# Norms moved within VectorE's batch, second expert weights read in place, one bank of scores

## The edit

Three things change. In VectorE's program for a batch, the two norms of slot q = 1 (for the attention's and the quantised block's input) go ahead of the residual add and its statistics, and the norm of slot q = 2 goes behind the gate's index search and the context's statistics. The second product of a tile reads the resident array eW2 with an address that TensorE works out from a register, so the copy into w2_now is gone, and TensorE loads each tile's expert number. The scores use one bank in all slots, and the bank that is freed takes the attention product, so that this no longer shares one with the V jobs.

```diff
--- before.py
+++ after.py
@@ -218,7 +218,6 @@
         assert taken[0] <= half_G
         taken[0] = half_G
         hbT = part(4 * FFC * 128).rearrange("p (i c s) -> p i c s", i=4, c=FFC)
-        w2_now = part(4 * FFC * D).rearrange("p (i c d) -> p i c d", i=4, c=FFC)
         ye = part(4 * D).rearrange("p (i d) -> p i d", i=4)
         wv = attnT[:, :, :, :].rearrange("p a c s -> p a (c s)")
         prep_flat = attnT[:, :, :, :].rearrange("p a c s -> p (a c s)")
@@ -266,8 +265,8 @@
 
         bank = [ctx.enter_context(nc.psum_tensor(f"bank{i}", [128, 512], F32)) for i in range(8)]
         SC0, PT, SC1, YH, GC, VO, T1, T2 = bank
-        SC = (SC0, SC1)
-        AT = VO[:, 256:512]
+        SC = (SC0, SC0)
+        AT = SC1[:, 0:256]
         POS = T2[:, 128:128 + E]
         COUNT = GC[:, 0:E]
         XT_BANK, H_BANK, Y_BANK = (SC0, PT), (SC1, GC), (VO, YH)
@@ -394,7 +393,7 @@
 
         counts = {e.engine: e.alloc_register(f"count_{i}") for i, e in enumerate((nc.vector, nc.gpsimd))}
         experts = {e.engine: [e.alloc_register(f"expert_{i}_{j}") for j in range(8)]
-                   for i, e in enumerate((nc.vector,))}
+                   for i, e in enumerate((nc.vector, nc.tensor))}
         block = ctx.enter_context(nc.Block())
 
 
@@ -749,9 +748,14 @@
 
             def tile(i, j, n=TILES):
                 if valid(i, n):
+                    if i == FULL:
+                        pe.wait_ge(m["tiles_known"], 2)
+                    expert(pe, i, i)
                     pe.wait_ge(m["xT_in"], i + 1)
                     pe.wait_ge(m["w1_in"], i + 1)
                     need(pe, m["hbT_in"], i - 1)
+                    if i == 0:
+                        pe.wait_ge(m["oT_ready"], 4 * B)
                     for c in range(FFC):
                         mm = pe.matmul(H_BANK[j % 2][:, 128 * c:128 * c + 128], w1_now[:, j % 4, 128 * c:128 * c + 128],
                                        xtT[:, j % 2, :], start=True, stop=True)
@@ -760,14 +764,12 @@
                     transpose_rows(i + 2, j + 2)
                 if valid(i - 2, n):
                     pe.wait_ge(m["hbT_in"], i - 1)
-                    pe.wait_ge(m["w2_in"], i - 1)
+                    e = expert_before(pe, i, 2)
                     need(pe, m["ye_in"], i - 3)
-                    if i == 2:
-                        pe.wait_ge(m["oT_ready"], 4 * B)
                     if i == 3:
                         pe.wait_ge(m["y_taken"], B)
                     for c in range(FFC):
-                        mm = pe.matmul(Y_BANK[j % 2][:, 0:D], hbT[:, (j + 2) % 4, c, :], w2_now[:, (j + 2) % 4, c, :], start=(c == 0), stop=(c == FFC - 1))
+                        mm = pe.matmul(Y_BANK[j % 2][:, 0:D], hbT[:, (j + 2) % 4, c, :], eW2[:, e, c, :], start=(c == 0), stop=(c == FFC - 1))
                     mm.then_inc(m["y_out"], 1)
 
             def first_rows():
@@ -776,6 +778,7 @@
                 pe.wait_ge(m["pT_ready"], 4 * B)
                 pe.wait_ge(m["V_ready"], V_JOBS)
                 pe.wait_ge(m["tiles_known"], 1)
+                pe.wait_ge(ld["moe"], 16 * (3 + E))
                 transpose_rows(0, 0)
                 transpose_rows(1, 1)
 
@@ -804,7 +807,7 @@
                     need(pe, m["hT_ready"], b + 1)
                     if s == 16:
                         pe.wait_ge(main_ready, 2)
-                    need(pe, m["exp_ready"], s - 1)
+                    need(pe, m["exp_ready"], s)
                     pe.matmul(SC[s % 2][:, 0:QH * JN], hT[:, k % 2, :],
                               G[:, g % 2, k, QH * q:QH * q + QH, :].rearrange("p h j -> p (h j)"),
                               start=True, stop=True).then_inc(m["s_done"], 1)
@@ -832,7 +835,7 @@
                     bt, qt, kt = back(b, q, k, 3)
                     need(pe, m["pT_ready"], t + 1)
                     n, vb = v_of(bt, qt)
-                    need(pe, m["V_ready"], max(n, v_jobs(s - 1)))
+                    need(pe, m["V_ready"], n)
                     need(pe, m["oT_ready"], t)
                     for i in range(QH):
                         half_of = DH * (i % 2)
@@ -853,7 +856,6 @@
                     x = 3 * gv + cv
                     need(pe, m["cv_ready"], 4 * (x + 1))
                     need(pe, m["V_ready"], n)
-                    need(pe, m["oT_ready"], s - 3)
                     for c in range(CC):
                         mm = split3(VO[:, 0:QH * DH], ctxv_hi[:, x % 2, c, :], ctxv_lo[:, x % 2, c, :],
                                     wv_hi[:, c, QH * DH * qv:QH * DH * (qv + 1)], wv_lo[:, c, QH * DH * qv:QH * DH * (qv + 1)],
@@ -1054,7 +1056,6 @@
                     t = s - 3
                     bt, qt, kt = back(b, q, k, 3)
                     need(act, m["oT_done"], t + 1)
-                    need(act, m["V_done"], v_jobs(s))
                     need(act, m["y_done"], bt - 1)
                     act.activation(attnT[:, kt % 2, 2 * qt:2 * qt + 2, :].rearrange("p c s -> p (c s)"), AT, ACT.Copy)\
                         .then_inc(m["oT_ready"], 1)
@@ -1338,10 +1339,6 @@
                     dve.tensor_tensor(ye[:, (j + 1) % 4, :], Y_BANK[(j + 1) % 2][:, 0:D], b2r[:, e, :], ALU.add).then_inc(m["ye_in"], 1)
                 if valid(i + 2, n):
                     take_weight(i + 2)
-                if valid(i, n):
-                    e = expert_before(dve, i, 0)
-                    need(dve, m["y_out"], i - 3)
-                    dve.tensor_copy(w2_now[:, i % 4, :, :], eW2[:, e, :, :]).then_inc(m["w2_in"], 1)
                 if valid(i - 1, n):
                     dve.wait_ge(m["xT_out"], i)
                     need(dve, m[f"ye_st{(i - 1) % 4}"], 16 * ((i - 9) // 4 + 1))
@@ -1418,21 +1415,21 @@
                         moments(b - 2, raw2, mv2, raw_sem[2], m["st2"])
                 if q == 1:
                     tile_of(s, 1)
+                    if valid(b + 1):
+                        need(dve, m["rs1"], b + 2)
+                        need(dve, m["hT_done"], b + 1)
+                        norm_by(h1[:, :], x_res[:, b + 1, :], mv1, r1).then_inc(m["h1_ready"], 1)
+                    if valid(b - 2):
+                        need(dve, m["rs2"], b - 1)
+                        need(dve, m["xT_done"], b - 2)
+                        norm_by(h2[:, :], x_res[:, b - 2, :], mv2, r2).then_inc(m["c_h2"], 1)
                     if valid(b - 3):
                         need(dve, m["w2_done"], b - 2)
                         need(dve, m["c_conv"], 5 * (b - 2))
                         dve.scalar_tensor_tensor(x_res[:, b - 3, :], T1[:, 0:D], back3[:, (k + 1) % 2:(k + 1) % 2 + 1],
                                                  x_res[:, b - 3, :], ALU.mult, ALU.add).then_inc(m["x3_ready"], 1)
-                    if valid(b + 1):
-                        need(dve, m["rs1"], b + 2)
-                        need(dve, m["hT_done"], b + 1)
-                        norm_by(h1[:, :], x_res[:, b + 1, :], mv1, r1).then_inc(m["h1_ready"], 1)
                     if valid(b - 3):
                         stats(b - 3, x_res[:, b - 3, :], raw3, raw_sem[3], m["x3_ready"])
-                    if valid(b - 2):
-                        need(dve, m["rs2"], b - 1)
-                        need(dve, m["xT_done"], b - 2)
-                        norm_by(h2[:, :], x_res[:, b - 2, :], mv2, r2).then_inc(m["c_h2"], 1)
                     if valid(b - 3):
                         moments(b - 3, raw3, mv3, raw_sem[3], m["st3"])
                     if valid(b - 2):
@@ -1457,10 +1454,6 @@
                     if valid(b - 4):
                         apart(dve, m["gate_done"], b - 3)
                         dve.max(best[:, :], T2[:, 0:E]).then_inc(m["c_gate"], 1)
-                    if valid(b - 3):
-                        need(dve, m["rs3"], b - 2)
-                        need(dve, m["T3_done"], b - 3)
-                        norm_by(h3[:, :], x_res[:, b - 3, :], mv3, r3).then_inc(m["h3_ready"], 1)
                     if valid(b - 4):
                         apart(dve, m["c_gate"], 3 * (b - 4) + 1)
                         dve.max_index(best_at[:, :], best[:, :], T2[:, 0:E]).then_inc(m["gate_taken"], 1)
@@ -1471,6 +1464,10 @@
                     if valid(b - 4):
                         dve.wait_ge(m["gate_taken"], b - 3)
                         dve.tensor_copy(at_all[:, b - 4, :], best_at[:, 0:2]).then_inc(m["c_gate"], 1)
+                    if valid(b - 3):
+                        need(dve, m["rs3"], b - 2)
+                        need(dve, m["T3_done"], b - 3)
+                        norm_by(h3[:, :], x_res[:, b - 3, :], mv3, r3).then_inc(m["h3_ready"], 1)
                     if valid(b - 2):
                         need(dve, m["rsc"], b - 1)
                         need(dve, m["dep_done"], b - 2)
```

## The program it belongs to

```python
x = x + tanh(g_xattn[0]) * L0_xattn(layernorm(x), ctx)   # 16 heads of 64, 77 keys and one null key, then a layernorm
x = x + tanh(g_ffn[0]) * L0_ffn(layernorm(x))            # rows and weights quantised, conv of 3 taps, silu, width 512
x = x + tanh(g_xattn[1]) * L1_xattn(layernorm(x), ctx)   # norms, scan over the patches, gather, one 128x128 product
x = x + tanh(g_ffn[1]) * L1_ffn(layernorm(x))            # mixture of experts, 2 of 8 a token:

gate_logits = xs @ Wg
weights, sel = top_k(gate_logits, 2)
h = relu(einsum('td,edf->etf', xs, W1) + b1[:, None, :])     # W1 (8, 128, 512)
out_e = einsum('etf,efd->etd', h, W2) + b2[:, None, :]       # W2 (8, 512, 128)
out = einsum('tk,tkd->td', softmax(weights), out_e[sel, tok[:, None]])
```

## Baseline

| | |
|---|---|
| Median of three runs | 849.59 us |
| Profiled execution, its own time | 846.16 us |
| Its span in the trace | 843.4 us |
| TensorE matmul busy | 768.3 us (91%) |
| TensorE weight load busy | 662.9 us (79%) |
| VectorE busy | 616.7 us (73%) |
| ScalarE busy | 568.6 us (67%) |
| GpSimd busy | 426.8 us (51%) |
| Chain that ended last | PE 74%, DVE 15%, issue 5%, POOL 2%, ACT 2% |

### Profiler output for the unedited kernel

How to read it: one execution, slowest core, us unless ns; L and a number is a source line. 1 busy time by engine, 2 the same in 40 slices (tenths; PEclk the granted TensorE clock), 3 DMA queues, 4 the chain that set the end, 5 groups by cost and what they waited for, 6 DMA issues and landing times.

```text
span 843.4 us, 22660 instructions
## 1 busy us (share of the span) xinstructions
PE 768.3 (91%) x6036; PEld 662.9 (79%) x6036; DVE 616.7 (73%) x2464; ACT 568.6 (67%) x2236; POOL 426.8 (51%) x881
## 2 busy tenths in 40 slices
PE   6899999999999999999999999998887798979982
PEld 5888888888878888888888888886565588979981
DVE  2945778777877777777777777778787676666567
ACT  4587776777777677777777767776566356646650
POOL 3012245655555455555665555555455466735542
PEclk9899999999999999999999999999899899999996
DMA  5501000000000000000000000022601012322265
GB/s 194 145 22 38 10 8 16 16 15 19 16 21 16 19 16 16 15 16 15 16 18 16 15 11 16 12 59 64 161 12 30 19 47 58 87 76 74 72 207 156
DMA packets 44324, 39.20 MB, mean 46 GB/s; under 512 B 10737, under 2 KB 38123, under 8 KB 44123
## 3 DMA queue, kind: packets, MB, share of 16 engines
q1 hardware_dynamic: 34792, 24.12, 10.6%
q0 software_dynamic: 4320, 8.89, 3.2%
q10 hardware_dynamic: 5088, 4.76, 1.8%
HBM read 25.69 MB, written 12.06 MB: 45 GB/s over the span
## 4 chain that ended last, share of the span: by engine, by line
PE 74%; DVE 15%; issue 5%; POOL 2%; ACT 2%; DMA 1%; DVEq 1%; ACTq 1%; SPq 0%; POOLq 0%
PE bank L740 12%; PE bank L741 9%; PE bank L742 9%; PE bank L839 8%; PE bank L808 6%; PE bank L942 6%; PE bank L756 6%; PE bank L770 6%; PE bank L816 5%; DVE xq L1445 2%; DVE z L1444 1%; DVE raw_x L1218 1%; PE bank L829 1%; DVE x_res L1598 1%; DVE qs L1441 1%
## 5 line engine op out<-in xcount | busy, mean ns | idle before, releaser
L563 POOL TENSOR_SCALAR var_x<-mv_x 128x1 f32<-128x1 f32 x96 | 35.4, 369 | 254.6 <-DVE mv_x L1223 253.7
L1050 ACT ACTIVATE probs<-bank,neg_top 128x78 f32<-128x78 f32 x512 | 157.8, 323 | 7.1 <-DVE neg_top L1379 6.9
L1036 ACT ACTIVATE probsT<-bank 78x512 f32<-78x512 f32 x128 | 75.9, 593 | 83.7 <-PE bank L816 83.3
L1050 ACT ACTIVATION_READ_ACCUMULATOR probs<-bank,neg_top 128x1 f32 x512 | 105.1, 205 | 0.0
L570 POOL DMA_INDIRECT ye_d<-G,row_out x71 | 71.1, 1001 | 56.4 <-DVE G L1338 45.8
L808 PE MATMUL bank<-G,hT 128*128 128x312 f32 x256 | 92.0, 441 | 0.5 <-ACT G L1085 0.5
L740 PE MATMUL bank<-ctxT_hi,A_lo 128*128 128x308 f32 x256 | 86.9, 339 | 1.3 <-DVE ctxT_lo L1448 1.3
L839 PE MATMUL bank<-probsT,V 78*64 78x128 f32 x1024 | 84.7, 286 | 2.9 <-ACT V L1069 2.3
L1379 DVE TENSOR_REDUCE neg_top<-bank 128x4 f32<-128x312 f32 x128 | 59.6, 465 | 36.7 <-PE bank L808 36.5
L770 PE MATMUL bank<-G 128*128 128x128 f32 x568 | 75.8, 276 | 7.5 <-DVE G L1338 5.4
L816 PEld LDWEIGHTS bank<-ident,probs 128*78 128x78 f32 x512 | 57.7, 118 | 30.7 <-DVE probs L1390 4.4
(11 more groups left out here) (266 smaller groups left out, 2175.0 us busy)
## 6 DMA issues: line engine op xcount, KB each, us to landing
xt<-xe_d SPq DMA_DIRECT2D x71, 64.5 KB, 2.1
patch<-ctx SPq DMA_DIRECT2D x34, 77.0 KB
rows<-ctx SPq DMA_DIRECT2D x30, 77.0 KB
G<-L_ffn_W SPq DMA_DIRECT2D x1, 2048.0 KB, 8.3
out<-x_res SPq DMA_DIRECT2D x8, 256.0 KB, 2.3
wv_lo<-ye_d ACTq DMA_DIRECT2D x3, 512.0 KB, 5.3
ye_d<-G,row_out POOLq DMA_INDIRECT x71
G<-L_xattn_Wkv SPq DMA_DIRECT2D x1, 1024.0 KB, 6.8
```

Of the source, the lines that this page charges most:

```text
L1036: act.activation(probsT[:, t % 2, :, :].rearrange("p h s -> p (h s)"), PT[0:JN, :], ACT.Copy)\
L1050: ins = act.activation(probs[:, s % 3, i, :], SC[s % 2][:, JN * i:JN * i + JN], ACT.Exp, bias=neg_top[:, s % 2, i:i + 1], accum_out=den[:, ...
```

## Forecast, written ahead of the run

The prediction took TensorE to bound the kernel nearly everywhere the change acts. It summed 849.6 + 11 (register load) - 3 (VectorE) + 3 (bank) + 3 (norm) = 863.6, say 863 us, between 851 and 882 eight times in ten.

## Measured

Slower: a run takes 0.83% more time than it did.

The changed kernel takes 855.86 us (median, 854.11 to 857.95); the kernel before took 849.56 us beside it. The ratio over the runs is 1.0083, with a 95% interval from 1.0064 to 1.0101 (the two medians alone give 1.0074): the change is slower, by 6.3 us from median to median. The profiled executions are 854.11 us (span 852.4) after and 846.16 us (span 843.4) before; the latter lies 3.4 us under its kernel's median, so the traces differ by more than the medians do.

What follows compares the result with a forecast made beforehand.

Steps and rivals of the forecast that it cites:

- the largest term of the sum: Tile stage: loading the expert's number into a TensorE register leaves 0.2 us exposed in about 55 tiles, 11 us.
- its gain: Where slots and tiles mix: VectorE, without its copies of the second weights, gives back 3 us.
- the two others: Attention batches: score matmul waits on one bank, 3 us; norm ahead of residual add delays quantised rows, 2 to 3 us.
- The terms are added up: Whole kernel: 849.6 + 11 - 3 + 3 + 3 = 863.6, say 863 us.

## Looking back

### Why the prediction came out in its range, and where its steps failed

The main cause of the measured outcome is one moved instruction: VectorE's norm ahead of the quantisation (h2), put in front of the residual add. With that norm alone put back into the full change, the kernel takes 846.97 us (0.9986 of the kernel before, interval 0.9964 to 1.0008) where the change takes 855.86 us (1.0083, 1.0064 to 1.0101). That is about 1% or 8 to 9 us. Of it, 6.5 us stand in the 24 batches from the first output product (the last product of a batch's first block) to the 25th, 466.2 us against 459.7, where the granted clock was 1.00 in both.

The forecast was 863 us, between 851 and 882, and slower. 855.86 us lies in the range, and the direction is right, but that is partly luck: the largest term of the sum did not exist, its gain was undersized, and the two others were too small. The errors partly cancelled.

- *TensorE's register load stays exposed by 0.2 us a tile, 11 us in all, and the freed VectorE gives 3 us back.* This step failed. With the weights read in place alone the kernel took 842.85 us against 849.76, 6.9 us faster, and a tile still took 1.90 us. VectorE's pause of 0.61 us ahead of its weight copy, which the forecast took for the price of the load, was no measure for TensorE, where the eight matmuls of the tile before, 0.97 us of weight loads, are queued ahead of it. The Trainium skill, page "TensorE: Matmul & The Clock Gate", section "Back-to-back issue gap", describes streams of weight loads and matmuls pipelined through a deep reorder window; the unchanged 1.90 us agrees with work queued ahead, while no run here shows the depth. The gain was undersized: six tiles in which VectorE also plans the remaining ones went from 18.1 to 15.0 us, and TensorE's wait for the bias adds from 5.4 to 1.4 us.
- *The norm waits for GpSimd's root, the residual add starts behind it, and the quantised rows come later: perhaps 0.1 us a batch, 2 to 3 us.* The mechanism was right, its size was too small by a factor of four or more. The three norms moved alone took 862.31 us against 849.76, 12.6 us more. The forecast counted only how long the root ends behind the old start of the add, 0.09 us. It left out that the norm itself, and not only its wait, now stands ahead of the add: 0.41 us from the start of the one to the start of the other. With the norms alone the add starts 0.52 us later behind the second product, and as nothing stands between the add and its statistics and moments any more, 0.20 us are won back: the first reduction of the quantisation comes 0.32 us later, TensorE's wait for the quantised rows grows from 0.55 to 0.85 us a batch, and a batch from 19.25 to 19.57 us. From the first output product to the 25th that makes 6.8 us, at a granted clock of 1.00 in both kernels. The last seven batches add 5.7 us, and in the last four of them TensorE is idle no longer than before (15.7 against 15.6 us), but the granted clock is 0.84 instead of 0.89. Neither of the other two norms does this: the norm of slot q = 2 alone gave 848.31 us against 849.76, the attention's norm alone 847.12 against 849.15.
- *One bank makes a score matmul wait for the exponentials: 0.1 us a batch, 3 us.* The wait was sized rightly, 0.12 us in slot q = 0 (3.59 to 3.71 us), but its place was wrong. With the bank alone the kernel took 855.63 us against 849.76, 5.9 us more, while a batch grew only from 19.25 to 19.29 us: what TensorE waits for the bank it no longer waits for the quantised rows. The forecast left out the filling of the pipeline: the first score matmuls followed each other after 2.2, 3.1 and 2.0 us and now follow after 2.8, 2.8 and 3.4, and from the first of them to the first output product it is 25.7 us instead of 23.2. In the last four batches this kernel lost 4.2 us more, but with no more idle time of TensorE (15.2 against 15.6 us) and a granted clock of 0.82 instead of 0.89; the full change with the one norm put back, which has one bank too, took 79.0 us there, at 0.89, against 79.3 before. So these 4.2 us are not the price of the wait.
- *The terms are added up.* The three parts alone come to 12.6 + 5.9 - 6.9 = 11.6 us, the change to 6.3. In the steady stretch norms and bank do not quite add, since the batch is 19.57 us with one bank and with two once the norms are moved. The other reason is the clock. Over the last four batches the granted clock was 0.89 before, 0.84 with the norms alone, 0.82 with the bank alone and 0.86 in the change; over the last 30 us of the batches (up to the last output product) it was 0.83, 0.77, 0.75 and 0.86, with TensorE idle for 6 to 8 us of the 30 in each. With two banks put back in the change the kernel took 859.35 us, 3.5 us more than the change, and showed three stretches of some 18 us at 0.91 among the tiles where the change had 1.00. The Trainium skill, page "TensorE: Matmul & The Clock Gate", section "Part 1: The HAM clock gate", lets the array's clock fall to 1.2 GHz when it was idle and return when it is busy. The traces agree as far as this: before the change the granted clock was 1.00 over the 24 batches in which TensorE was idle for 12 us of 459, and 0.89 over the last four, in which it was idle for 15.6 us of 79.3. But nearly the same idle time went with 0.89 and with 0.82. What decides in which runs the lower level lasts longer is open, so of the 5.3 us that are missing from the sum no exact split can be given.

### What to carry to other kernels

An instruction that waits for another engine's result goes behind the independent work that is ready, not in front of it, and the gaps inside a dependent chain (add, statistics, moments) are the place for it. Moving it ahead costs its wait and its own time: here the chain started 0.52 us later and only 0.20 us came back from the gaps. A wait that is added in front of an existing wait of the same engine for a third one can cost little in the steady stretch (0.04 us a batch here): look for its price where the pipeline fills (2.5 us here). Before a longer stretch is put down to a wait, compare the engine's idle time and the granted clock of both kernels in it. Before a register load is priced on a busy engine, see how much work is queued ahead of it, and not what it costs on an engine that stands idle.

### What the runs showed of the hardware that was not expected

A register load and register addresses on TensorE cost nothing visible next to 17 matmuls of one tile (1.90 us with and without). On VectorE, one 128x128 tensor_scalar of the quantisation takes up to twice its time in many batches, but not always the same one. In the kernel before it is the last (0.59 us, from 405.22 to 405.81) and the one ahead of it takes 0.29; in the change it is the one ahead (0.57 us, from 413.02 to 413.59) and the last takes 0.29. Both long ones end as an indirect DMA instruction of GpSimd does (404.68 + 1.10 = 405.78 and 412.46 + 1.10 = 413.56). In the middle of the kernel the pattern repeats every four batches: before, mostly two of four have a long one (0.59 us); in the change three of four (0.57, 0.57 and 0.50 us), and in the fourth, where GpSimd runs no such instruction at that moment, both take 0.29. Every one of 0.5 us or more in the two traces ends 0.02 to 0.03 us behind such a GpSimd instruction. No run took this instruction away, so it is a coincidence in time and not a shown cause. The longer operation adds 0.16 us a batch to the chain before and 0.19 us in the change (means of 18 batches), so it explains little of the difference.
